# Moving VectorE's low part of the attention output to the head of the next step

## The chip, the core and the metric

The kernel runs on one core of a Trainium2 chip. A core has five engines that run their own instruction streams and meet at semaphores: the tensor engine (PE, with its weight load shown apart as PEld), VectorE (DVE), ScalarE (ACT), GpSimd (POOL) and SyncE (SP), which here only issues DMA transfers. The metric is the device time of one execution in microseconds (us). Before the change it was 1129.03 us, the median of three runs (1128.73 to 1129.77).

## The reference

The program is two layers of gated attention and feed-forward on x of 16 x 64 tokens with 512 channels, all in float32. The change lies in the third of the four sublayers, an attention with 32 query heads, 8 key and value heads of 128 channels, and rotary positions:

```
x = x + tanh(g_xattn[0]) * windowed_attention(layernorm(x), ctx)
x = x + tanh(g_ffn[0])   * base_plus_routed_lora(layernorm(x))
x = x + tanh(g_xattn[1]) * rotary_attention(layernorm(x), ctx, mask)   # the change is here
x = x + tanh(g_ffn[1])   * gated_ffn_with_4bit_weights(layernorm(x))

# rotary_attention
q = rope(query @ wq); k = rope(key @ wk); v = value @ wv      # 4 query heads share a k, v
attn = softmax(q @ k.T / sqrt(128) + mask)
out = (attn @ v) @ wo
```

## The kernel before

Every large matrix product is made of three passes, so that a fast format gives nearly float32: each operand is split into a high part (ACT copies it into the rounded format) and a low part (the value less the high part, by DVE or GpSimd), and PE does high x high, high x low and low x high (`three_passes`, L754 to L756).

The rotary attention is one software pipeline over tiles. A tile is one key/value head (8) and one block of 128 tokens (8), so there are 64 of them. Step n = `step_number(b, c)` runs from 0 to 66; each of the engines has its own `step` function that is called once for every step, and what an engine does in a step is done in the order written there. In step n:

- PE (L1613): turns the probabilities of tile n-2 (`turn`, L1586), does a projection of queries or keys for the slot to come (`project`), the output projection of tile n-3 (`project_out`), the weighted sum of tile n-2 (`weighted`, L1599), further projections, and the scores of tile n+1 (L1574). A slot is four steps; its five projections stand in the steps with n mod 4 = 0 (two, one ahead of `project_out` and one behind it), 1 (two, likewise) and 2 (one ahead of it, and the values' behind it). Where n mod 4 = 3 there is none, only `turn_v`.
- ACT (L1385): copies the turned probabilities (`turned`), does the exponentials of tile n (`exps`, L1370), the high part of a piece of the weights (`high_part`, L209), and `high_out` of tile n-2 (L1383), which writes `oh`, the high part of the weighted sum.
- DVE (L1476): the mask and minimum of tile n (`minimum`, L1444, L1449), for the dequantization of the last sublayer's weights `subtract_zeros` (L877), a rotary unit (`rotary`, L1433 to L1435), `add` of tile n-3 (L1470, which adds the projected tile to x), `low_out` of tile n-2 (L1465, `ol` = weighted sum - `oh`), `probabilities` of tile n (L1455, L1459), `multiply_scales` (L886), a second rotary unit, and `unpack_weights` (L867). Rotary units follow PE's projections. Dequantization goes on in the steps 1 to 43.
- GpSimd (L1304): the sums that end a rotary unit (L1297, L1301), the low part of a piece of the weights (`low_piece`, L214), and `gather_scales` (L858, a DMA that it issues).
- SP (L1266): loads the pieces of the weights and the packed words, and stores dequantized weights.

The waits that tie `low_out` to the rest are these. It waits for `oh` of its tile (`oh_ready`). `project_out` of a tile waits for the tile's `ol_ready`, and `weighted` of tile m waits for `ol_ready` of tile m-1, since both use the same two banks of PSUM. `low_out` reads those banks. The last steps (b = 3 with c from 12 on, so steps 60 to 66) have no projections left.

Of the kernel before, what the change touches and what calls it, by code (L numbers as in the profile page):

```python
# [33 lines left out]
TPH = HALF // P  # L34
# [827 lines left out]
def unpack_weights(dve, g, u):  # L862

    rows, cols = unit_shape(u)
    raw = g["qraw"][0:rows, u % 2, 0:cols]
    dve.wait_ge(g["q_landed"][u % 2], 16 * (u // 2 + 1))
    dve.tensor_scalar(raw, raw, g["nib"][0:rows, 0:1], 15, ALU.logical_shift_right, ALU.bitwise_and).then_inc(g["qn_ready"], 1)  # L867


def subtract_zeros(dve, g, u):  # L870

    rows, cols = unit_shape(u)
    dve.wait_ge(g["qn_ready"], u + 1)
    dve.wait_ge(g["sz_landed"][u % 2], 16 * (u // 2 + 1))
    if u >= 2:
        dve.wait_ge(g["w_stored"][u % 2], 16 * (u // 2))
    dve.tensor_tensor(g["dq"][0:rows, u % 2, 0:cols], g["qraw"][0:rows, u % 2, 0:cols], g["sz"][0:rows, u % 2, cols:2 * cols],  # L877
                      ALU.subtract).then_inc(g["q_used"], 1)


def multiply_scales(dve, g, u):

    rows, cols = unit_shape(u)
    w = g["dq"][0:rows, u % 2, 0:cols]
    dve.wait_ge(g["q_used"], u + 1)
    dve.tensor_tensor(w, w, g["sz"][0:rows, u % 2, 0:cols], ALU.mult).then_inc(g["w_ready"], 1)  # L886
# [250 lines left out]
def rotary_attention(nc, a, g):  # L1137
# [10 lines left out]
    PAIRS, SLOTS2, STEPS2 = NKV // 2, 2 * NHALF, 2 * NHALF * TPH  # L1148
# [8 lines left out]
    def projecting(c, last):  # L1157

        return not (last and c // TPH + 1 >= SLOTS2)

    def tile_exists(c, last):
        return c >= 0 and not (last and c >= STEPS2)
# [9 lines left out]
    def step_number(b, c):  # L1172
        return STEPS2 * b + c

    def unit_at(n):

        return n - 1 if 1 <= n <= Q_UNITS else None
    with ExitStack() as ctx:
# [60 lines left out]
        def by_batch(buf, c):  # L1239

            return buf[:, c % 2, :].rearrange("p (h k q) -> p k h q", h=GRP, k=BT)
# [178 lines left out]
        def _(dve):  # L1420
            def rotary(b, sl, p):

                r = NROT * sl + p
                count = NROT * SLOTS2 * b + r
                bank = ps[:, PROJ[BANK_OF[p]], :].rearrange("p (b t) -> p b t", t=C)
                dve.wait_ge(proj_done, count + 1)
                if r >= 2:
                    dve.wait_ge(rope_ready, count - 1)
                A = ra[:, r % 2, :].rearrange("p (b t) -> p b t", t=C)
                R_ = rb[:, r % 2, :].rearrange("p (b t) -> p b t", t=C)  # L1430
                nb = HALF // C
                hd = DK // 2
                dve.tensor_tensor(A, bank, cs[:, 0, :].unsqueeze(1).broadcast_to([P, nb, C]), ALU.mult)  # L1433
                dve.tensor_tensor(R_[0:hd], bank[hd:DK], cs[0:hd, 1, :].unsqueeze(1).broadcast_to([hd, nb, C]), ALU.mult)
                dve.tensor_tensor(R_[hd:DK], bank[0:hd], cs[hd:DK, 1, :].unsqueeze(1).broadcast_to([hd, nb, C]), ALU.mult)\  # L1435
                   .then_inc(rope_a, 1)

            def minimum(b, c):

                i, m = c % NT, step_number(b, c)  # L1440
                dve.wait_ge(sc_done, m + 1)
                if c >= 2:
                    dve.wait_ge(pr_ready, m - 1)
                dve.scalar_tensor_tensor(s[:, c % 2, :].rearrange("p (h k) -> p h k", h=HP),  # L1444
                                         ps[:, SC, 0:KEYS].rearrange("p (h k) -> p h k", h=HP), -SCALE,
                                         mask[:, i, :].unsqueeze(1).broadcast_to([P, HP, BT * C]), ALU.mult, ALU.subtract)\
                   .then_inc(masked, 1)
                dve.wait_ge(masked, m + 1)
                dve.tensor_reduce(mn[:, c % 2, :], s[:, c % 2, :].rearrange("p (u k) -> p u k", u=GROUPS), AX.X, ALU.min)\  # L1449
                   .then_inc(min_ready, 1)  # L1450

            def probabilities(b, c):
                m = step_number(b, c)
                dve.wait_ge(exp_ready, GROUPS * (m + 1))
                dve.reciprocal(rs[:, c % 2, :], sm[:, c % 2, :]).then_inc(rs_ready, 1)  # L1455
                dve.wait_ge(rs_ready, m + 1)
                if c >= 2:
                    dve.wait_ge(aT_done, m - 1)
                dve.tensor_tensor(pr[:, c % 2, :].rearrange("p (u k) -> p u k", u=GROUPS),  # L1459
                                  s[:, c % 2, :].rearrange("p (u k) -> p u k", u=GROUPS),  # L1460
                                  rs[:, c % 2, :].unsqueeze(2).broadcast_to([P, GROUPS, C]), ALU.mult).then_inc(pr_ready, 1)

            def low_out(b, c):
                dve.wait_ge(oh_ready, step_number(b, c) + 1)
                dve.tensor_tensor(by_batch(ol, c), weighted_sum, by_batch(oh, c).bitcast(F32), ALU.subtract).then_inc(ol_ready, 1)  # L1465

            def add(b, c, last):
                i, m = c % NT, step_number(b, c)
                dve.wait_ge(wo_done, m + 1)
                dve.scalar_tensor_tensor(x[:, i, :], ps[:, WO[c % 2], :], gate[:, 1:2], x[:, i, :], ALU.mult, ALU.add)\  # L1470
                   .then_inc(x_ready, 1)
                if last and c >= NT:
                    dve.wait_ge(x_ready, m + 1)
                    row_sums(dve, g, st, i)

            def step(b, c, last=False):  # L1476
                sl, j = c // TPH, c % TPH
                if tile_exists(c, last):
                    minimum(b, c)
                u = unit_at(step_number(b, c))  # L1480
                if u is not None:
                    subtract_zeros(dve, g, u)
                units = ROTARY_OF[j] if projecting(c, last) else ()
                for p in units[:1]:
                    rotary(b, sl + 1, p)
                if tile_exists(c - 3, last):
                    add(b, c - 3, last)
                if tile_exists(c - 2, last):
                    low_out(b, c - 2)
                if tile_exists(c, last):  # L1490
                    probabilities(b, c)
                if u is not None:
                    multiply_scales(dve, g, u)
                for p in units[1:]:
                    rotary(b, sl + 1, p)
                if u is not None and u + 1 < Q_UNITS:
                    unpack_weights(dve, g, u + 1)
# [14 lines left out]
            for c in range(HEAD):  # L1512
                step(0, c)
# [3 lines left out]
            for c in BODY:  # L1517
                step(PAIRS - 1, c, last=True)
# [442 lines left out]
```

## Time and profile before

| | |
|---|---|
| median of three runs | 1129.03 us |
| the profiled execution | 1129.77 us |
| its span | 1128.0 us |
| PE busy | 1022.8 us, 91% |
| PEld busy | 736.1 us, 65% |
| DVE busy | 787.3 us, 70% |
| ACT busy | 346.6 us, 31% |
| POOL busy | 458.5 us, 41% |

The span reaches from the first instruction to the last. The page cuts it into 40 equal slices of 28.2 us, and gives for each the busy share in tenths (9 is 90% or more) and the granted clock of PE in tenths of full speed:

```profile
PE   5688888787587999999999999999999978999998
DVE  4899988858757898888988888986666554232223
POOL 3566655645524553544435544443333103132121
PEclk8899989868788999999999999999999998999999
```

The rotary attention fills the slices 13 to 33. Rows of a timeline give the start in us from the span's start, the duration, the engine, the line and the operation, what it writes and reads, and in brackets how long the engine had been idle before it and who ended the idle time. Consecutive instructions of an engine can overlap by some hundredths of a us. Matmuls overlap each other more, so that their starts tell their pace.

### The profile page before, as it was taken

What the parts mean: (1) busy time and instruction counts of PE and PEld (TensorE: products, weight loads), DVE (VectorE), ACT (ScalarE), POOL (GpSimd) and SP (SyncE); (2) the same over time, 40 slices, a digit from 0 to 9 for tenths busy, and PEclk for the clock granted to TensorE, in tenths of its full rate; (3) what the DMA queues carried; (4) which work ended last, traced back from release to release, by engine and by line L of the source; (5) the groups of instructions that cost most, each with busy time, mean ns of one, the idle gap of its engine ahead of it and who ended that gap; (6) DMA issues with size and microseconds to landing.
All of it is one profiled execution on the core that took longest, in us unless ns stands there. A gap on an engine that the chain in (4) does not pass through costs nothing. (4 is left out here: it accounts for less than half of the span.)

```text
span 1128.0 us, 13349 instructions
## 1 busy us (share of the span) xinstructions
PE 1022.8 (91%) x4696; PEld 736.1 (65%) x4696; DVE 787.3 (70%) x1251; ACT 346.6 (31%) x926; POOL 458.5 (41%) x296
## 2 busy tenths in 40 slices
PE   5688888787587999999999999999999978999998
PEld 2333333345356777777777777777777756888787
DVE  4899988858757898888988888986666554232223
ACT  3333333213202333443333424334243323222121
POOL 3566655645524553544435544443333103132121
PEclk8899989868788999999999999999999998999999
DMA  7000000000230333443333434531010006120001
GB/s 268 1 1 0 1 1 1 1 0 20 60 92 17 120 121 98 122 154 96 100 119 122 156 110 140 177 99 47 26 41 1 1 1 184 47 57 15 1 0 75
DMA packets 60962, 75.91 MB, mean 67 GB/s; under 512 B 8444, under 2 KB 44068, under 8 KB 60888
## 3 DMA queue, kind: packets, MB, share of 16 engines
q1 hardware_dynamic: 56032, 57.66, 16.2%
q0 software_dynamic: 4144, 17.04, 4.7%
q8 instruction: 38, 0.62, 0.2%
q10 hardware_dynamic: 720, 0.36, 0.1%
q14 instruction: 28, 0.23, 0.1%
HBM read 64.37 MB, written 10.68 MB: 67 GB/s over the span
## 5 line engine op out<-in xcount | busy, mean ns | idle before, releaser
L1301 POOL TENSOR_TENSOR shared<-shared 128x512 f32<-128x512 f32 x64 | 84.0, 1312 | 178.9 <-DVE shared L1435 178.8
L1370 ACT ACTIVATE c_xn<-c_xn,c_mn 128x64 f32<-128x64 f32 x256 | 86.0, 337 | 151.8 <-DVE c_mn L1449 151.8
L754 PE MATMUL ps<-woh,oh 128*128 128x512 f32 x256 | 103.8, 405 | 5.5 <-DVE ol L1465 5.5
L754 PE MATMUL ps<-xh,wqh 128*128 128x512 f32 x256 | 106.6, 416 | 0.4 <-DVE shared L1435 0.4
L756 PE MATMUL ps<-woh,ol 128*128 128x512 f32 x256 | 101.4, 396 | 0.0
L755 PE MATMUL ps<-wol,oh 128*128 128x512 f32 x256 | 101.1, 395 | 0.0
L756 PE MATMUL ps<-xh,wql 128*128 128x512 f32 x256 | 100.5, 393 | 0.0
L755 PE MATMUL ps<-xl,wqh 128*128 128x512 f32 x256 | 99.9, 390 | 0.0
L540 DVE TENSOR_TENSOR r<-ps,vpad 128x512 f32<-128x512 f32 x128 | 79.4, 683 | 27.9 <-PE ps L629 27.9
L372 POOL TENSOR_TENSOR r<-r 128x1024 f32<-128x1024 f32 x32 | 77.1, 2410 | 50.8 <-DVE r L540 50.8
L1433 DVE TENSOR_TENSOR shared<-ps,cs 128x512 f32<-128x512 f32 x80 | 54.9, 686 | 36.1 <-PE ps L756 36.1
L1470 DVE SCALAR_TENSOR_TENSOR x<-ps,gate,x 128x512 f32<-128x512 f32 x64 | 48.0, 750 | 40.5 <-PE ps L756 39.7
L1574 PEld LDWEIGHTS ps<-shared 128*128 128x128 f32 x512 | 66.3, 193 | 9.3 <-issue 5.8
L754 PE MATMUL ps<-xh,wh 128*128 128x512 f32 (+1 forms) x176 | 68.7, 390 | 1.0 <-POOL wl L1723 1.0
L1574 PE MATMUL ps<-shared 128*128 128x64 f32 x512 | 65.3, 271 | 4.2 <-POOL shared L1301 3.6
L756 PE MATMUL ps<-xh,wl 128*128 128x512 f32 (+1 forms) x176 | 68.5, 389 | 0.0
L755 PE MATMUL ps<-xl,wh 128*128 128x512 f32 (+1 forms) x176 | 68.5, 389 | 0.0
L1459 DVE TENSOR_TENSOR c_xn<-c_xn,c_rs 128x256 f32<-128x256 f32 x64 | 61.6, 962 | 2.2
L1723 POOL TENSOR_TENSOR wl<-wf,wh 128x512 fp32r<-128x512 f32 (+1 forms) x22 | 28.6, 1320 | 82.8 <-ACT wh L1733 82.8
L1465 DVE TENSOR_TENSOR ol<-ps,oh 128x512 fp32r<-128x512 f32 x64 | 44.0, 688 | 25.6 <-ACT oh L1383 25.6
L1383 ACT ACTIVATE oh<-ps 128x512 fp32r<-128x512 f32 x64 | 38.0, 593 | 75.0 <-PE ps L1599 75.0
L629 PE MATMUL ps<-turned,spread 128*128 128x512 f32 x128 | 54.3, 507 | 7.4 <-DVE r L540 5.9
(172 smaller groups left out, 2364.1 us busy)
## 6 DMA issues: line engine op xcount, KB each, us to landing
stage<-in_wq SPq DMA_DIRECT2D x16, 512.0 KB, 4.3
stage<-in_wo SPq DMA_DIRECT2D x16, 512.0 KB, 4.1
w_wide<-dq SPq DMA_DIRECT2D x32, 172.0 KB, 4.9
wf<-w_wide SPq DMA_DIRECT2D x20, 256.0 KB, 3.1
qraw<-in_gate_qweight SPq DMA_DIRECT2D x16, 172.0 KB, 4.1
qraw<-in_up_qweight SPq DMA_DIRECT2D x16, 172.0 KB, 3.8
qraw<-in_down_qweight SPq DMA_DIRECT2D x10, 256.0 KB, 4.6
w_down<-dq SPq DMA_DIRECT2D x10, 256.0 KB, 5.7
```

The source lines that it names most:

```text
L372: pool.tensor_tensor(r2[:, 2 * m:2 * m + 2, :], r[:, w:w + 2, :], r[:, w + GW:w + GW + 2, :], ALU.add).then_inc(rsum_ready, 1)
L540: dve.tensor_tensor(r[:, w, :], RING[(2 + n) % 3], vpad[:, i % 3, w:w + D], ALU.mult)\
L629: pe.matmul(RING[(2 + n) % 3], spread[:, w % GW, :], turned[:, w // GW, :], start=True, stop=True)\
L754: pe.matmul(dst, lh, rh, start=(first and c == 0), stop=False)
L755: pe.matmul(dst, lh, rl, start=False, stop=False)
L756: last = pe.matmul(dst, ll, rh, start=False, stop=(final and c == chunks - 1))
L1301: pool.tensor_tensor(qT[:, h * TPH:(h + 1) * TPH, :, p - 1, :], turn(ra), turn(rb), ALU.add)\
L1370: act.activation(part, part, ACT.Exp, scale=-1.0, bias=mn[:, c % 2, u:u + 1], accum_out=sm[:, c % 2, u:u + 1]).then_inc(exp_ready, 1)
L1433: dve.tensor_tensor(A, bank, cs[:, 0, :].unsqueeze(1).broadcast_to([P, nb, C]), ALU.mult)
L1459: dve.tensor_tensor(pr[:, c % 2, :].rearrange("p (u k) -> p u k", u=GROUPS), s[:, c % 2, :].rearrange("p (u k) -> p u k", u=GROUPS), rs[:, ...
L1470: dve.scalar_tensor_tensor(x[:, i, :], ps[:, WO[c % 2], :], gate[:, 1:2], x[:, i, :], ALU.mult, ALU.add)\
L1574: last = pe.matmul(dst[:, u * C:(u + 1) * C], qT[:, i, k, 2 * hp:2 * hp + 2, :].rearrange("p h t -> p (h t)"), kT[:, i * P + k * C:i * P + ...
```

## The change

On DVE, `low_out` of a tile leaves its place between `add` and `probabilities` and goes to the first place of the next step. In the last four-step slot and behind it (`early`, c from 12 on with b = 3) it keeps its old place; step 60, the first of these, does one at either place.

```diff
--- before.py
+++ after.py
@@ -1475,6 +1475,10 @@
 
             def step(b, c, last=False):
                 sl, j = c // TPH, c % TPH
+
+                early = last and c >= STEPS2 - TPH
+                if tile_exists(c - 3, last) and not (last and c > STEPS2 - TPH):
+                    low_out(b, c - 3)
                 if tile_exists(c, last):
                     minimum(b, c)
                 u = unit_at(step_number(b, c))
@@ -1485,7 +1489,7 @@
                     rotary(b, sl + 1, p)
                 if tile_exists(c - 3, last):
                     add(b, c - 3, last)
-                if tile_exists(c - 2, last):
+                if early and tile_exists(c - 2, last):
                     low_out(b, c - 2)
                 if tile_exists(c, last):
                     probabilities(b, c)
```

No instruction is added or taken away (1046 rows on DVE in both). How DVE's stream moves, first where step 2 goes over into step 3 (n mod 4 = 2, no second rotary unit; `ol` is the low part, `c_rs` and the second `c_xn` the probabilities, `dq` and `qraw` the dequantization). Before:

```order
L1465 TENSOR_TENSOR ol<-ps,oh 128x2x4x64
L1455 RECIPROCAL c_rs<-c_sm 128x4
L1459 TENSOR_TENSOR c_xn<-c_xn,c_rs 128x256
L886 TENSOR_TENSOR dq<-dq,sz 128x344
L867 TENSOR_SCALAR qraw<-qraw,nib 128x344
L1444 SCALAR_TENSOR_TENSOR c_xn<-ps,mask 128x256
```

and after:

```order
L1455 RECIPROCAL c_rs<-c_sm 128x4
L1459 TENSOR_TENSOR c_xn<-c_xn,c_rs 128x256
L886 TENSOR_TENSOR dq<-dq,sz 128x344
L867 TENSOR_SCALAR qraw<-qraw,nib 128x344
L1465 TENSOR_TENSOR ol<-ps,oh 128x2x4x64
L1444 SCALAR_TENSOR_TENSOR c_xn<-ps,mask 128x256
```

L1465 has gone behind the probabilities, L886 and L867, and stands right ahead of the mask L1444 of the next step. The second place is DVE at the end of step 4 and the start of step 5, where a second rotary unit (`shared`, L1433 to L1435) lies between. Before:

```order
L1470 SCALAR_TENSOR_TENSOR x<-ps,gate,x 128x512
L1465 TENSOR_TENSOR ol<-ps,oh 128x2x4x64
L1455 RECIPROCAL c_rs<-c_sm 128x4
L1459 TENSOR_TENSOR c_xn<-c_xn,c_rs 128x256
L886 TENSOR_TENSOR dq<-dq,sz 128x344
L1433 TENSOR_TENSOR shared<-ps,cs 128x512
L1434 TENSOR_TENSOR shared<-ps,cs 64x512
L1435 TENSOR_TENSOR shared<-ps,cs 64x512
L867 TENSOR_SCALAR qraw<-qraw,nib 128x344
L1444 SCALAR_TENSOR_TENSOR c_xn<-ps,mask 128x256
```

and after:

```order
L1470 SCALAR_TENSOR_TENSOR x<-ps,gate,x 128x512
L1455 RECIPROCAL c_rs<-c_sm 128x4
L1459 TENSOR_TENSOR c_xn<-c_xn,c_rs 128x256
L886 TENSOR_TENSOR dq<-dq,sz 128x344
L1433 TENSOR_TENSOR shared<-ps,cs 128x512
L1434 TENSOR_TENSOR shared<-ps,cs 64x512
L1435 TENSOR_TENSOR shared<-ps,cs 64x512
L867 TENSOR_SCALAR qraw<-qraw,nib 128x344
L1465 TENSOR_TENSOR ol<-ps,oh 128x2x4x64
L1444 SCALAR_TENSOR_TENSOR c_xn<-ps,mask 128x256
```

L1465 now also stands behind the whole rotary unit. The third place is DVE in the steps 59 and 60, where the old place comes back (L678 takes the sums for the next norm). Before:

```order
L678 BN_STATS stats<-x 128x6
L1465 TENSOR_TENSOR ol<-ps,oh 128x2x4x64
L1455 RECIPROCAL c_rs<-c_sm 128x4
L1459 TENSOR_TENSOR c_xn<-c_xn,c_rs 128x256
L1444 SCALAR_TENSOR_TENSOR c_xn<-ps,mask 128x256
L1449 TENSOR_REDUCE c_mn<-c_xn 128x4
L1470 SCALAR_TENSOR_TENSOR x<-ps,gate,x 128x512
L678 BN_STATS stats<-x 128x6
```

and after:

```order
L678 BN_STATS stats<-x 128x6
L1455 RECIPROCAL c_rs<-c_sm 128x4
L1459 TENSOR_TENSOR c_xn<-c_xn,c_rs 128x256
L1465 TENSOR_TENSOR ol<-ps,oh 128x2x4x64
L1444 SCALAR_TENSOR_TENSOR c_xn<-ps,mask 128x256
L1449 TENSOR_REDUCE c_mn<-c_xn 128x4
L1470 SCALAR_TENSOR_TENSOR x<-ps,gate,x 128x512
L678 BN_STATS stats<-x 128x6
```

Only tile 57's L1465 has moved there, behind L1455 and L1459; from the next tile on the streams are alike.

## Rows read from the trace of the kernel before

**Rows 1.** Busy time by window: busy us (instructions) of each engine, clock, DMA.

```profile
390.00:890.00 500.00, 499.41 (x2514) 392.02 (x2513) 402.98 (x673) 181.70 (x631) 215.03 (x150) 1.00 0.31 100
```

**Rows 2.** Waits, 390 to 890 us: who <- whom: us, times, longest.

```profile
DVE ol L1465 <- ACT oh L1383: 25.4, 39, 1.8
...
PE ps L1574 <- DVE c_xn L1444: 0.6, 1, 0.6
```

**Rows 3.** Timeline of DVE, steps 26 and 27: start, us, engine, line.

```profile
593.60 1.52 DVE L867 TENSOR_SCALAR qraw<-qraw,nib 128x344 int32<-128x344 int32 x1
...
595.05 0.41 DVE L1444 SCALAR_TENSOR_TENSOR c_xn<-ps,mask 128x256 f32<-128x256 f32 x1
...
598.70 0.75 DVE L1470 SCALAR_TENSOR_TENSOR x<-ps,gate,x 128x512 f32<-128x512 f32 x1
599.38 0.69 DVE L1465 TENSOR_TENSOR ol<-ps,oh 128x512 fp32r<-128x512 f32 x1
...
600.19 2.52 DVE L1459 TENSOR_TENSOR c_xn<-c_xn,c_rs 128x256 f32<-128x256 f32 x1
...
603.37 0.41 DVE L1444 SCALAR_TENSOR_TENSOR c_xn<-ps,mask 128x256 f32<-128x256 f32 x1
```

**Rows 4.** Timeline of PE, same steps, where the output projections start.

```profile
595.10 0.39 PE L754 MATMUL ps<-woh,oh 128*128 128x512 f32 x1
...
602.49 0.48 PE L754 MATMUL ps<-woh,oh 128*128 128x512 f32 x1
```

**Rows 5.** Timeline of DVE, steps 2 and 3.

```profile
386.00 0.69 DVE L1465 TENSOR_TENSOR ol<-ps,oh 128x512 fp32r<-128x512 f32 x1 [0.19 <-ACT oh L1383]
...
390.81 0.40 DVE L867 TENSOR_SCALAR qraw<-qraw,nib 128x344 int32<-128x344 int32 x1 [0.33 <-DMA qraw<-in_gate_qweight]
391.12 0.42 DVE L1444 SCALAR_TENSOR_TENSOR c_xn<-ps,mask 128x256 f32<-128x256 f32 x1
```

**Rows 6.** Timeline of PE, step 3.

```profile
386.83 0.47 PE L754 MATMUL ps<-woh,oh 128*128 128x512 f32 x1 [0.85 <-DVE ol L1465]
...
391.68 0.52 PE L1574 MATMUL ps<-shared 128*128 128x64 f32 x3 [0.59 <-DVE c_xn L1444]
```

**Rows 7.** Timeline of GpSimd (POOL), steps 25 and 26.

```profile
593.65 1.28 POOL L1301 TENSOR_TENSOR shared<-shared 128x512 f32<-128x512 f32 x1 [4.16 <-DVE shared L1435]
594.89 1.40 POOL L214 TENSOR_TENSOR wkvl<-stage,wkvh 128x512 fp32r<-128x512 f32 x1
...
598.75 1.30 POOL L1301 TENSOR_TENSOR shared<-shared 128x512 f32<-128x512 f32 x1 [1.25 <-DVE shared L1435]
600.00 2.42 POOL L214 TENSOR_TENSOR wql<-stage,wqh 128x1024 fp32r<-128x1024 f32 x1
```

**Rows 8.** Timeline of DVE, masks of steps 7 and 43.

```profile
425.60 0.41 DVE L1444 SCALAR_TENSOR_TENSOR c_xn<-ps,mask 128x256 f32<-128x256 f32 x1
...
747.74 0.48 DVE L867 TENSOR_SCALAR qraw<-qraw,nib 96x512 int32<-96x512 int32 x1 [1.08 <-DMA qraw<-in_down_qweight]
748.14 0.41 DVE L1444 SCALAR_TENSOR_TENSOR c_xn<-ps,mask 128x256 f32<-128x256 f32 x1
```

**Rows 9.** Timeline of PE, output projections of tiles 4 and 40.

```profile
423.62 0.48 PE L754 MATMUL ps<-woh,oh 128*128 128x512 f32 x1
...
745.58 0.48 PE L754 MATMUL ps<-woh,oh 128*128 128x512 f32 x1
```

**Rows 10.** Timeline of PE, the idle time ahead of the first scores.

```profile
361.62 1.94 PE L1574 MATMUL ps<-shared 128*128 128x64 f32 x8 [3.62 <-POOL shared L1301]
```

**Rows 11.** Busy time by window, with the granted clock (PEclk).

```profile
358.00:364.00 6.00, 2.38 (x11) 2.31 (x11) 3.97 (x5) 0.00 (x0) 4.55 (x4) 0.72 0.01 3
364.00:370.00 6.00, 6.00 (x21) 4.77 (x20) 2.12 (x5) 1.43 (x8) 4.42 (x3) 0.71 0.55 175
914.00:920.00 6.00, 4.08 (x18) 2.68 (x18) 3.30 (x7) 1.11 (x3) 0.00 (x0) 1.00 0.00 0
```

**Rows 12.** Timeline of DVE, step 59.

```profile
893.16 0.67 DVE L1465 TENSOR_TENSOR ol<-ps,oh 128x512 fp32r<-128x512 f32 x1
```

## The prediction

> **What bounds the kernel now.** I read the page's busy shares first: the tensor engine (PE) leads. Then the stage that the edit touches, by a window from 390 to 890 us: PE is busy for 499.4 of 500 us, at a granted clock of 1.00, VectorE (DVE) for 403 [rows 1]. The waits of the same window say why DVE idles: 25.4 us until ScalarE has written `oh`. PE itself waits for DVE in a single place there, 0.6 us [rows 2]. So PE sets the end of this stage, everything else is hidden behind it, and the edit can win next to nothing in it; what it can do is make PE wait.
>
> Names for what follows: step n (0 to 66), phase n mod 4. In step n, DVE does the mask and minimum of tile n, a rotary unit in phases 0 to 2, `add` of tile n-3, `low_out` of tile n-2, the probabilities of tile n, the scales, a second rotary unit in phases 0 and 1, and `unpack`. PE's output projection of tile t, in step t+3, waits for that tile's `low_out`. The edit moves `low_out` of tile t from the middle of step t+2 to the head of step t+3. Nothing is added or removed; the question is one of lateness: when does DVE reach the head of step t+3, and when does PE want that tile?
>
> **How late DVE is.** The first instruction of DVE's step is the mask (L1444), the place where the moved instruction now stands. In the typical steps 26 and 27 it starts at 595.05 and 603.37 [rows 3], while PE starts the projections of the tiles three back at 595.10 and 602.49 [rows 4], with no wait, as `low_out` was done a few us earlier. With `low_out` at the head, it starts where the mask started, and PE starts its projection after its 0.69 us plus the handover; in the first step it was 386.00 to 386.83, 0.83 together [rows 5, 6]. I take 0.75, since in that instance PE was also coming out of an idle stretch. The stall is then (mask start + 0.75 - projection start): 0.70 and 1.63 us here. DVE does not simply catch up by the saved wait, for these reasons:
> - Phases 1 and 2. The step before ends with a rotary unit that waits for PE's own projection anyway, so whatever DVE saves earlier goes into that wait. After the unit comes `unpack`, L867. It took 1.52 us against some 0.4 when free, since GpSimd's rotary sum held the port from 593.65 [rows 3, 7]. The delay is anchored to PE and comes back after every stall.
> - Phase 3. The step before has no second rotary unit, but its probabilities (L1459) take 2.52 us from 600.19, ending with GpSimd's 2.42 us weight subtraction from 600.00 [rows 3, 7]; the mask follows at 603.37. Removing `low_out` (599.38) lets L1459 start 0.6 us earlier, but the same `low_out` work has been put in at the head of that step, so it starts about when it did.
> - Phase 0. The step before has no rotary unit on DVE at all, while PE has a whole projection to do ahead of the one that waits: no stall.
>
> **The sum.** For every tile whose step still has dequantization on DVE (tiles 0 to 43) I subtract the two starts.
> 1. Tile 0: the mask of step 3 starts at 391.12, after an `unpack` whose data came by DMA at 390.81 [rows 5]; PE's projection began at 386.83 [rows 6]. Stall 391.12 + 0.75 - 386.83 = 5.0. PE's recorded 0.59 before its scores at 391.68 [rows 6] goes. Net 4.4.
> 2. Phase 1, tiles 2, 6, ... 42 (11 of them): 0.6, 0, 0.7, 0.7, 0.7, 0.7, 0, 0.8, 0.1, 1.1, 0. In the first and the 1.1 DVE was late by its own queue, which a stall heals in part; I take 4.7 for 5.4. The zeros are steps in which `unpack` got in ahead of GpSimd.
> 3. Phases 2 and 3 together. In phase 3 DVE does not wait for PE, so the 0.7 us stall of phase 2 is contained in the difference of phase 3, and only the latter counts. Ten tiles, 4 to 40: 2.7, 1.7, 1.8, 1.6, 2.7, 1.6, 2.8, 2.8, 3.3, 3.3 (first: mask 425.60, projection 423.62; last: 748.14 and 745.58 [rows 8, 9]), together 24.3. In the tiles 8, 16, 24, 32, 40 `unpack` waits for a load or nearly so (1.08 us at 747.74 [rows 8]); in the others L1459 may pass before the 2.4 us subtraction takes hold, which saves a part of 0.4 us each. I take 22.
> 4. The tail: steps from 60 on keep the old place, and tiles from 44 on have a DVE that is early. Only tile 57 moves behind L1455 and L1459 of step 59, which is on the path: `low_out` started at 893.16, right behind L678, without idle time [rows 12], and goes some 0.55 later (L1455 and L1459 take 0.17 and 0.4). 0.5.
> 5. The clock. It fell after PE had been idle for 3.62 us before 361.62 [rows 10]: 0.72 and 0.71 of full over the next two windows of 6 us [rows 11], which is (0.28 + 0.29) x 6 = 3.4 us of full-clock time, of which PE used about 2.9. In the tail, with idle gaps of 1 to 2 us in every step, it stays at 1.00 [rows 11]. Tile 0's stall (5 us, over 0.8 that were there) is longer than 3.62: 2.9. Six stalls of 2.0 to 2.8 us (tiles 4, 20, 28, 32, 36, 40) lie between the two: 0 to 6 x 2.9 = 17; I take 4, nearer to the tail's rows.
> Sum: 4.4 + 4.7 + 22 + 0.5 + 2.9 + 4 = 38.5 us. The profiled execution was 1129.77 us (1.8 outside its span of 1128.0), so 1168.3, and 0.7 less against the median of 1129.03: 1167 to 1168. Forecast 1167 us, 3.4% slower. Its own range: item 3 by its full 24.3 or by 18 if more passes GpSimd, item 2 between 3 and 7 (all or fewer `unpack` caught), item 5 between 0 and 17: 1156 to 1182.
>
> What is gained back: nothing behind it. The gate and up stage starts when this one ends.
>
> **What a held port means.** L1459 ran for 2.52 us and ended 0.3 us after GpSimd's subtraction [rows 3, 7]. L867, which had been waiting since 593.60, got through at 595.12 between two GpSimd instructions, while the second already shows as started at 594.89 [rows 3, 7].
> The Trainium skill (SBUF — State Buffer, "Who interferes with whom") says that a VectorE instruction with two SBUF inputs and a GpSimd one that reads SBUF exclude each other, and that the one that issues first holds the shared pair for the whole instruction; the trace agrees with the length and the end of both waits.
> For the changed kernel this is the open point: L1459 would now already be waiting when GpSimd's sum ends (about 0.9 us after the rotary unit, the sum ends at 1.35) and gets through as L867 did. Then L886 and L867 follow directly on it. If GpSimd's subtraction goes in between, they wait for its 2.4 us and nothing is won (my forecast); if DVE keeps the port, they pass too.
>
> **Rivals.**
> - A, DVE keeps the port (0.2). Then phase 3 of the tiles 4, 12, 20, 28, 36 shrinks from 13.3 (their five entries) to the 0.7 of phase 2 in four of them, 2.8: 10.5 less, and some 2 of item 5 go. The other five tiles stay, since `unpack` there starts at the landing of its data, as at 747.74 [rows 8], or shortly behind it. 38.5 - 12.5 = 26: about 1155 us. For it: DVE's instructions follow each other with an overlap of 0.07 us (598.70 + 0.75 against 599.38, rows 3). Against: GpSimd is waiting when L1459 ends.
> - B, the clock (0.1). Each of the six long stalls, and some of 1.6, lets it fall: 17 or more in place of 4, 1182 to 1190. For it: rows 10; against: the tail.
> - C, faster (0.03). DVE no longer waits for `oh` (25.4 us, rows 2), and if this brings it to the head of the next step at least 0.75 us ahead of PE's projection in every phase, `low_out` costs nothing and the two recorded PE waits of the first steps (0.85 and 0.59, rows 6) go: 1127.6. It decides from a lead of 0.75 us; the rows show a lead of 0.05 and a lag of 0.88 (rows 3 against 4), and the saved wait is used up ahead of a rotary unit. Speaks for it only that the early phase 0 has room.
> - D, nothing (0.04). The stalls of PE are short and hidden, since its instructions are queued: within 0.2%. Against it: 499.4 of 500 us busy leaves nothing to hide in.
>
> **Chances.** Forecast 0.63, A 0.2, B 0.1, C 0.03, D 0.04. Slower by over 0.2% (about what can be told from no change here) 0.94, within 0.04, faster 0.02. The range for 8 in 10 takes in A and the lower part of B: 1148 to 1183.
>
> **What would show it.** In the changed kernel's rows: PE's idle time ahead of the output projection (L754 with woh, oh), released by DVE's `ol`, grows to about 30 us; the idle time of DVE ahead of `ol` falls from 25 to near nothing outside the tail; the mask rows of phases 1 and 2 come 0.6 behind the `ol` row and that one 1.5 behind the rotary unit. PE's busy time between 390 and 890 falls by 5 to 6%. Item 1 is right if PE idles 5 to 6 us before about 392; item 5 by the granted clock just after it. If L886 in phase 2 runs unhindered and `ol` starts about 2.4 us earlier than the forecast, it is A. The prediction is wrong as a whole if DVE reaches the head of its step ahead of PE: then PE shows no wait for `ol`.

## The result and the profile after

The changed kernel took 1170.41 us (median of 4 runs, 1168.65 to 1170.88), the kernel before 1128.88 (four runs, 1128.52 to 1129.77): a ratio of 1.036, interval 1.035 to 1.038, slower by 41.5 us. The forecast was 1167 in a range of 1148 to 1183. The profiled executions took 1171.48 and 1129.77 us; their spans are 1169.7 and 1128.0 us.

From the changed kernel's page, the busy time of each engine (share, instructions), and one group of instructions (busy us, mean ns of one, idle time of the engine ahead of it and its releaser):

```profile
PE 1037.1 (89%) x4696; PEld 741.4 (63%) x4696; DVE 796.0 (68%) x1251; ACT 349.8 (30%) x926; POOL 457.7 (39%) x296
...
L754 PE MATMUL ps<-woh,oh 128*128 128x512 f32 x256 | 108.8, 425 | 32.9 <-DVE ol L1465 28.1
```

The work is the same; what is new is that PE stands for 28.1 us in front of the output projection until `low_out` has written `ol`; before it was 5.5.

Waits of the changed kernel, 390 to 890 us, as in [rows 2] (who <- whom: us, times, longest); the lines of PE and of DVE come from separate lists:

```profile
DVE shared L1433 <- PE ps L756: 58.1, 41, 2.3
DVE x L1470 <- PE ps L756: 46.9, 34, 4.4
...
PE ps L754 <- DVE ol L1465: 23.0, 22, 6.1
PE ps L754 <- issue: 4.8, 5, 1.2
```

and the same two lines of DVE in the kernel before:

```profile
DVE shared L1433 <- PE ps L756: 30.6, 37, 1.7
...
DVE x L1470 <- PE ps L756: 21.2, 25, 2.2
```

DVE won nothing that the end would show: its waits for PE before the rotary unit and before `add` grew from 51.8 to 105.0 us, by more than the 25.4 that it no longer waits for `oh`.

The longest line of [rows 2], `ol` waiting for ScalarE's `oh` (25.4 us), has no counterpart: the operand is there long before DVE gets to it. Where PE had one wait of 0.6 us it now has 22 for `ol`, one of them 6.1 us, and five short ones that the view books under issue although they lie at the same instruction.

Busy time by window, as in [rows 1] and [rows 11] (PE, PEld, DVE, ACT, POOL, then granted clock, DMA share, GB/s):

```profile
390.00:890.00 500.00, 476.30 (x2318) 367.26 (x2318) 386.57 (x629) 172.06 (x583) 205.08 (x144) 0.98 0.31 100
...
385.00:391.00 6.00, 0.83 (x8) 0.59 (x7) 5.39 (x5) 1.55 (x4) 4.99 (x4) 0.72 0.68 211
391.00:397.00 6.00, 5.09 (x12) 3.84 (x12) 1.94 (x5) 2.38 (x9) 2.42 (x2) 0.50 0.47 155
...
510.00:516.00 6.00, 5.55 (x19) 4.00 (x20) 2.43 (x7) 1.69 (x9) 0.73 (x1) 0.72 0.74 234
```

PE's 499.4 of 500 us have become 476.3, and the clock, 1.00 in this stage before, falls to 0.50 at the first stall and again for shorter times later on.

Timeline of DVE in the changed kernel, end of step 25 to the start of step 27, the same place in the program as [rows 3]:

```profile
617.17 1.53 DVE L867 TENSOR_SCALAR qraw<-qraw,nib 128x344 int32<-128x344 int32 x1
618.62 0.68 DVE L1465 TENSOR_TENSOR ol<-ps,oh 128x512 fp32r<-128x512 f32 x1
619.23 0.41 DVE L1444 SCALAR_TENSOR_TENSOR c_xn<-ps,mask 128x256 f32<-128x256 f32 x1
...
622.58 0.75 DVE L1470 SCALAR_TENSOR_TENSOR x<-ps,gate,x 128x512 f32<-128x512 f32 x1
...
623.45 0.75 DVE L1459 TENSOR_TENSOR c_xn<-c_xn,c_rs 128x256 f32<-128x256 f32 x1
624.12 2.73 DVE L886 TENSOR_TENSOR dq<-dq,sz 128x344 f32<-128x344 f32 x1
626.78 0.39 DVE L867 TENSOR_SCALAR qraw<-qraw,nib 128x344 int32<-128x344 int32 x1
627.09 0.68 DVE L1465 TENSOR_TENSOR ol<-ps,oh 128x512 fp32r<-128x512 f32 x1
```

GpSimd (POOL) over the same stretch, the counterpart of [rows 7]; in brackets the idle time ahead and its releaser:

```profile
617.22 1.29 POOL L1301 TENSOR_TENSOR shared<-shared 128x512 f32<-128x512 f32 x1 [4.66 <-DVE shared L1435]
618.46 1.39 POOL L214 TENSOR_TENSOR wkvl<-stage,wkvh 128x512 fp32r<-128x512 f32 x1
...
622.63 1.28 POOL L1301 TENSOR_TENSOR shared<-shared 128x512 f32<-128x512 f32 x1 [1.67 <-DVE shared L1435]
623.88 2.60 POOL L214 TENSOR_TENSOR wql<-stage,wqh 128x1024 fp32r<-128x1024 f32 x1
```

And PE where output projections start; the third and fourth row belong to the stretch just shown:

```profile
391.91 0.77 PE L754 MATMUL ps<-woh,oh 128*128 128x512 f32 x1 [6.08 <-DVE ol L1465]
...
433.73 0.50 PE L754 MATMUL ps<-woh,oh 128*128 128x512 f32 x1 [1.52 <-DVE ol L1465]
...
619.36 0.50 PE L754 MATMUL ps<-woh,oh 128*128 128x512 f32 x1 [0.53 <-DVE ol L1465]
...
627.87 0.47 PE L754 MATMUL ps<-woh,oh 128*128 128x512 f32 x1 [0.79 <-issue]
```

Read the three together. Step 26 (phase 2): the unit's last product is ready, GpSimd's sum runs from 617.22 to 618.51, `unpack` (L867) needs 1.53 us beside it, `low_out` starts at its end, PE gets going 0.74 us behind that start. Step 27 (phase 3): `add` at 622.58, the probabilities pass in 0.75 us, but GpSimd's subtraction has begun at 623.88, and the scales (L886) end at 626.85, 0.37 us behind it. `low_out` follows, and PE starts 0.78 behind its start. `low_out` takes 0.68 us in all of this; what makes it late is the two short instructions that were put ahead of it. Beside GpSimd they take 1.1 and 2.2 us more than alone (L867 0.4 alone, L886 0.5), which is called "held" below.

To find where the 41.7 us between the spans arise, I subtract, for every tile, the start of its output projection in the kernel before from that in the changed one. Wherever the difference grows from one tile to the next, time is lost:

| where | forecast, us | measured, us |
|---|---|---|
| tiles 0 and 1: the stall of step 3 and the clock behind it | 4.4 + 2.9 | 5.1 + 1.8 |
| phase 1, tiles 2 to 42 | 4.7 | 4.2 (six of 0.6 to 0.8, five of nothing) |
| phases 2 and 3, tiles 3 to 40 | 22 (24.3 by its list) | 24.1 (7.8 in phase 2, 16.3 in phase 3) |
| later falls of the clock, tiles 13, 21, 29, 37 | 4 | 6.1 (1.4 to 1.6 each) |
| tile 57 | 0.5 | 0.5 |
| sum | 38.5 | 41.7 |

The later falls of the clock are counted at the tile behind the one that waits. Between tiles 41 and 56, and in the tail from step 60 on, nothing is lost or won.

### The profile page after: what moved, and what is told of

It reads as the page before. It is cut to its first block and busy times, and to the rows that moved or that the text cites. A ratio compares the mean times of both kernels' runs of the same rounds, so it can differ in the third digit from the quotient of the medians.

```text
span 1169.7 us, 13349 instructions
## 1 busy us (share of the span) xinstructions
PE 1037.1 (89%) x4696; PEld 741.4 (63%) x4696; DVE 796.0 (68%) x1251; ACT 349.8 (30%) x926; POOL 457.7 (39%) x296
## 5 line engine op out<-in xcount | busy, mean ns | idle before, releaser
L754 PE MATMUL ps<-woh,oh 128*128 128x512 f32 x256 | 108.8, 425 | 32.9 <-DVE ol L1465 28.1
L754 PE MATMUL ps<-xh,wqh 128*128 128x512 f32 x256 | 106.6, 416 | 0.4 <-DVE shared L1435 0.4
L756 PE MATMUL ps<-woh,ol 128*128 128x512 f32 x256 | 104.7, 409 | 0.0
L755 PE MATMUL ps<-wol,oh 128*128 128x512 f32 x256 | 104.3, 408 | 0.0
L1433 DVE TENSOR_TENSOR shared<-ps,cs 128x512 f32<-128x512 f32 x80 | 54.9, 687 | 70.6 <-PE ps L756 70.6
L754 PEld LDWEIGHTS ps<-woh,oh 128*128 128x128 f32 x256 | 50.1, 196 | 54.1 <-DVE ol L1465 31.8
L754 PE MATMUL ps<-xh,wh 128*128 128x512 f32 (+1 forms) x176 | 68.7, 390 | 1.0 <-POOL wl L1727 1.0
L754 PEld LDWEIGHTS ps<-xh,wqh 128*128 128x128 f32 x256 | 48.1, 188 | 18.2 <-issue 8.6
```

What stands on the lines that cost most here:

```text
L754: pe.matmul(dst, lh, rh, start=(first and c == 0), stop=False)
L755: pe.matmul(dst, lh, rl, start=False, stop=False)
L756: last = pe.matmul(dst, ll, rh, start=False, stop=(final and c == chunks - 1))
```

## Experiments

All start from the kernel before. The first five move `low_out` for some of the tiles only, by a condition on the tile's number t, and otherwise leave it in the middle of the step:

```diff
+moved = lambda t: t % 4 == 0 and 4 <= t <= 40
+if tile_exists(c - 3, last) and moved(step_number(b, c - 3)):
+    low_out(b, c - 3)
 if tile_exists(c, last):
     minimum(b, c)
...
-if tile_exists(c - 2, last):
+if tile_exists(c - 2, last) and not moved(step_number(b, c - 2)):
     low_out(b, c - 2)
```

In the profiled executions of the first four runs PE comes to the output projection of tile 0 by 1.3 to 3.0 us earlier than in that of the kernel before, ahead of everything that was moved. The differences of starts given below leave this out, so that their sum can lie above the measured difference by about as much.

**Phase 3 alone** (the condition shown).

> Only the ten tiles 4, 8, ... 40 have low_out at the head of the next step; the others keep the old place. Theory L (lateness: PE stalls by the mask's start + 0.75 - projection start, and phase 2's stall is contained in phase 3's): the ten stalls stay nearly whole though the phase 2 tiles are not moved, 20 to 24 us, less some 0.3 each since L1459 starts earlier, and come in single pieces of 1.5 to 3 us, after which the clock falls in at least four places at 1.5 us each: +26 to +32 us over the kernel before, 1158 on the median. Theory E (every moved low_out costs the same, 41.5 us over 58 moved tiles, 0.72 each): +7 us. Theory S (the stalls add up by phase as in the changed kernel's trace, phase 3 alone 16.3 without tile 0, and 6 of clock): +22 us.

Measured: 1158.40 us against 1129.09, ratio 1.027 (1.024 to 1.029), +29.3. Its waits from 390 to 890 us:

```profile
PE ps L754 <- DVE ol L1465: 11.6, 5, 2.8
...
PE ps L754 <- issue: 8.0, 5, 2.4
```

and one of its windows, with the granted clock (0.51) behind the busy times:

```profile
576.00:582.00 6.00, 5.17 (x12) 3.80 (x12) 1.96 (x5) 1.44 (x8) 0.97 (x1) 0.51 0.70 234
```

Ten waits in front of L754, 19.6 us together; the ten tiles cost 22.1 us by the difference of starts (2.1, 1.5, 2.6, 1.5, 2.5, 1.5, 2.6, 2.0, 3.1, 2.7). The clock adds 10.2 more: five falls, two of them twice as long as the others (0.51 over a whole window, 2.8 us lost; the others 1.5). That is 32.2 together, against 28.8 by which the span is longer, with PE 3.0 us early at tile 0. So phase 3 is the bulk of the loss, and on its own each stall there is longer than in the changed kernel.

**Phase 2 alone.** Only the condition differs:

```diff
-moved = lambda t: t % 4 == 0 and 4 <= t <= 40
+moved = lambda t: t % 4 == 3 and t <= 57
```

> Only the tiles 3, 7, ... 55 (n mod 4 = 3, used by PE in phase 2) are moved. Theory L: 0.7 to 0.8 for each of tiles 3 to 39 whose unpack is caught by GpSimd's rotary sum (7 to 10 of them), nothing later, no fall of the clock: +5 to +8 us. Theory E: 14 x 0.72 = +10 us. If phase 3 is really contained in a common difference, this and the phase 3 run together cost more than the 24 us that both cost in the changed kernel.

Measured: 1136.28 against 1129.09, ratio 1.007 (1.005 to 1.009). Ten tiles lose 0.7 to 0.8 us each, 7.1 together, and the tile behind each of them another 0.1, so 8.2, with no fall of the clock. With phase 3 alone (22.1) that makes 30.3, and in the changed kernel both together cost 24.1: a stall of phase 2 has already delayed PE when DVE is late in phase 3. This is the containment that item 3 of the prediction assumed, and three quarters of it are there (6.2 of 8.2).

**Phase 1 alone.**

```diff
-moved = lambda t: t % 4 == 0 and 4 <= t <= 40
+moved = lambda t: t % 4 == 2 and t <= 57
```

> Only the tiles 2, 6, ... 54 (n mod 4 = 2, used by PE in phase 1) are moved. Theory L: the changed kernel's stalls in this phase, 4 to 5 us, nothing on top, no fall of the clock: +4 to +5 us. Theory E: 14 x 0.72 = +10 us.

Measured: 1135.30 against 1129.09, ratio 1.007 (1.005 to 1.009). The tiles of phase 1 lose 5.6 us: seven about 0.7, two 0.3. The tiles behind them lose 0.1 each, 0.9 together. This is more than the 4 to 5 expected: tiles 14, 22 and 30 stall here and not in the changed kernel.

**Phase 0, and everything from tile 44 on.** The part that was to cost nothing but tile 57.

```diff
-moved = lambda t: t % 4 == 0 and 4 <= t <= 40
+moved = lambda t: t % 4 == 1 and t <= 57 or 44 <= t <= 57
```

> Moved are the tiles 1, 5, ... 57 (used by PE in phase 0) and all of 44 to 57, 25 in all. Theory L: no PE wait in phase 0 and none behind the dequantization, 0.5 us at tile 57 alone: +0.5 us, 0.05%, same. Theory E: 25 x 0.72 = +18 us. A theory that the removed oh wait gives time back: up to 1 us faster.

Measured: 1133.41 against 1129.09, ratio 1.004 (1.003 to 1.006): +4.3 and not +0.5, a miss. PE in this kernel, the projection of tile 1:

```profile
395.08 0.50 PE L754 MATMUL ps<-woh,oh 128*128 128x512 f32 x1 [2.01 <-DVE ol L1465]
```

and what stands ahead of its `low_out` on DVE, with GpSimd beside it:

```profile
391.80 2.63 DVE L867 TENSOR_SCALAR qraw<-qraw,nib 128x344 int32<-128x344 int32 x1
...
391.81 2.42 POOL L214 TENSOR_TENSOR wql<-stage,wqh 128x1024 fp32r<-128x1024 f32 x1 [2.69 <-ACT wqh L209]
```

Tile 1 waits 2.0 us, and the clock falls just behind it (0.75 in the window from 396 to 402), which costs 1.5 more. The tiles 33 and 37 lose 0.3 each, tile 57 0.5, and 44 to 56 nothing. "Phase 0: no stall" was thus too broad: there is no rotary unit in the step ahead, but there is an `unpack`, and at step 3 it is held by GpSimd's subtraction. It did not show in the changed kernel: there PE and GpSimd come later by the stall of tile 0, the subtraction starts at 395.05, and the `unpack` of step 3, at 399.05, takes 0.39 us.

**Tile 0 alone.**

```diff
-moved = lambda t: t % 4 == 0 and 4 <= t <= 40
+moved = lambda t: t == 0
```

> Only tile 0's low_out is moved. Theory L: PE stalls 5.1 us, its later wait of 0.6 goes, and the clock falls for about 10 us as in the changed kernel: +6 to +7.5 us over the kernel before. If the clock part is not caused by this stall, +4.4 us. Theory E (0.72 per moved tile): +0.7 us.

Measured: 1135.00 against 1128.05, ratio 1.006 (1.004 to 1.008). Windows of this kernel around the stall:

```profile
386.00:392.00 6.00, 0.00 (x0) 0.00 (x0) 5.36 (x5) 0.58 (x2) 4.50 (x3) 0.64 0.85 261
392.00:398.00 6.00, 5.96 (x16) 4.31 (x16) 1.53 (x4) 2.38 (x9) 2.41 (x1) 0.51 0.30 104
```

A single instruction moved once, and PE does nothing in six microseconds, then goes on at half its clock. 5.2 us at tile 0 and 1.7 at tile 1: 6.9, near the forecast (7.3). DVE ahead of this `low_out`, and GpSimd:

```profile
385.92 3.91 DVE L1459 TENSOR_TENSOR c_xn<-c_xn,c_rs 128x256 f32<-128x256 f32 x1
...
390.90 0.40 DVE L867 TENSOR_SCALAR qraw<-qraw,nib 128x344 int32<-128x344 int32 x1 [0.64 <-DMA qraw<-in_gate_qweight]
...
387.20 2.35 POOL L214 TENSOR_TENSOR wql<-stage,wqh 128x1024 fp32r<-128x1024 f32 x1
```

Most of it is the probabilities (L1459), 3.91 us in place of 0.4, which end 0.28 us behind GpSimd's subtraction. The wait of `unpack` for its data adds 0.64 and isn't needed for the stall: in the kernel with the narrowed subtraction below (not narrowed yet at step 2) it doesn't wait at all, L1459 and L886 take 4.0 us between them, and tile 0 loses 5.5. And the next two places, where no `unpack` stands ahead of `low_out`, lose 4.5 and 4.4 us at the tiles 0 and 1.

The five parts alone make 54 us, the changed kernel has 41.5. Most of the difference lies in three places: the overlap of phases 2 and 3 (6.2), the clock (10.2 for phase 3 alone, 6.1 in the changed kernel) and tile 1 (3.5 and nothing).

**Another place: behind the probabilities, same step.** If DVE's order itself were the fault, any later place would cost.

```diff
-if tile_exists(c - 2, last):
-    low_out(b, c - 2)
-if tile_exists(c, last):
-    probabilities(b, c)
+if tile_exists(c, last):
+    probabilities(b, c)
+if tile_exists(c - 2, last):
+    low_out(b, c - 2)
```

(Steps from 60 on keep the old order.)

> low_out of tile n-2 stays in step n and goes only behind the probabilities of tile n (L1455, L1459), ahead of L886, the second rotary unit and unpack; the last steps from 60 on keep the old order. This is the same removal of the wait for oh ahead of the probabilities, without crossing a step. Theory L: low_out ends 0.6 to 2.5 us later than before, still ahead of PE's projection except in the phase 3 tiles with a late L1459 (it would end near 603.4 where PE starts at 602.5): 0 to +8 us, and tile 0 about +3 (L1459 took 3.2 us there). Theory W (anything that takes the wait for oh out of DVE's stream costs or wins the same): +41 us like the changed kernel, or a gain.

Measured: 1134.41 against 1128.05, ratio 1.006 (1.004 to 1.007). DVE and PE at the first two output projections:

```profile
385.68 3.90 DVE L1459 TENSOR_TENSOR c_xn<-c_xn,c_rs 128x256 f32<-128x256 f32 x1
389.51 0.68 DVE L1465 TENSOR_TENSOR ol<-ps,oh 128x512 fp32r<-128x512 f32 x1
...
390.33 0.77 PE L754 MATMUL ps<-woh,oh 128*128 128x512 f32 x1 [4.71 <-DVE ol L1465]
```

The probabilities take 3.90 us here, where 0.4 is their free time, and `low_out` and PE wait behind them. With the clock that is 4.5 of the 6.3 us that this kernel loses by the difference of starts (the rest: 1.1 at tile 28, where L1459 takes 3.92 us in the same way, 0.2 at 40, 0.5 at 57). For the other tiles before 44 being later by L1455 and L1459 costs nothing, even where L1459 is held: PE's projection comes later still.

**Still later: behind the second rotary unit, ahead of `unpack`.** This takes `unpack`, and only it, from ahead of `low_out`.

```diff
+moved = lambda t: t <= 57
-if tile_exists(c - 2, last):
+if tile_exists(c - 2, last) and not moved(step_number(b, c - 2)):
     low_out(b, c - 2)
...
 for p in units[1:]:
     rotary(b, sl + 1, p)
+if tile_exists(c - 2, last) and moved(step_number(b, c - 2)):
+    low_out(b, c - 2)
 if u is not None and u + 1 < Q_UNITS:
     unpack_weights(dve, g, u + 1)
```

> low_out of tile n-2 stands in step n behind the second rotary unit but ahead of unpack (L867), one instruction earlier than in the changed kernel. Theory L: in phases 1 and 2 it no longer waits for GpSimd's rotary sum and PE's stalls there (4.2 and 7.8 us) go; in phase 3 it still stands behind L886, which GpSimd's weight subtraction holds: PE's total of phases 2 and 3 stays near 24 less 0.3 for each of ten tiles, in larger single pieces, and the clock falls at least as often; tile 0 as before less 0.7. Together +32 to +37 us, 1163 on the median. A theory in which unpack's delay alone makes the loss: under +12 us.

Measured: 1157.47 against 1128.05, ratio 1.026 (1.025 to 1.028). DVE of this kernel at the end of step 26:

```profile
616.90 2.73 DVE L886 TENSOR_TENSOR dq<-dq,sz 128x344 f32<-128x344 f32 x1
619.55 0.68 DVE L1465 TENSOR_TENSOR ol<-ps,oh 128x512 fp32r<-128x512 f32 x1
```

All stalls of phases 1 and 2 are gone, as expected: there it was `unpack`, held by GpSimd's rotary sum, and nothing else. Phase 3 keeps its stalls, 18.6 us over ten tiles, since L886 still stands ahead of `low_out` with 2.73 us; 21 were expected. The total, 29.4 us, lies below the +32 to +37 expected: the clock falls three times (4.6 us) where four or more were expected, and the tiles 0 and 1 cost 4.4 in place of 6.2.

**GpSimd's hold taken away.** The changed place (by the condition `t <= 57`), and from the third key and value head on the subtraction of GpSimd covers 8 of the elements of its last axis only. Part of the low halves of the query, key and value weights is not computed there.

```diff
+lo, st, hi = piece_view(g, odd, piece, "l"), stage_view(g, piece), piece_view(g, odd, piece, "h").bitcast(F32)
+if piece_number(pair, odd, piece) >= 2 * PIECES:
+    lo, st, hi = lo[:, :, 0:8], st[:, :, 0:8], hi[:, :, 0:8]
-pool.tensor_tensor(piece_view(g, odd, piece, "l"), stage_view(g, piece),
-                   piece_view(g, odd, piece, "h").bitcast(F32), ALU.subtract).then_inc(g["low_ready"], 1)
+pool.tensor_tensor(lo, st, hi, ALU.subtract).then_inc(g["low_ready"], 1)
```

> The changed kernel, but from the third key/value head on GpSimd's weight subtraction (L214) covers 8 columns of each group in place of all of them, so it is done in well under a us; this leaves the low parts of those weights out of the result. Theory L: it is GpSimd's 2.4 us hold that makes phase 3 late, so from tile 8 on PE's stalls of phase 3 (1.1 to 2.3 each, 14.4 together) and the four later falls of the clock (6.1) go, while phases 1 and 2 keep 0.7 to 0.8 for each caught unpack, since the rotary sum is as it was: 41.7 - 14.4 - 6.1 = +21 us over the kernel before, 1150. If unpack's data come no earlier, as I had assumed for tiles 8, 16, 24, 32, 40, 1 to 1.5 us stay at each of these: +27. Theory T (DVE is late by its own work, not by the port): no change from 1170.

Measured: 1153.17 against 1128.76, ratio 1.022 (1.020 to 1.024). DVE at the end of step 26, and GpSimd (line numbers are higher by 2, GpSimd's by 3):

```profile
616.70 0.75 DVE L1461 TENSOR_TENSOR c_xn<-c_xn,c_rs 128x256 f32<-128x256 f32 x1
617.37 0.56 DVE L888 TENSOR_TENSOR dq<-dq,sz 128x344 f32<-128x344 f32 x1
...
618.17 0.68 DVE L1467 TENSOR_TENSOR ol<-ps,oh 128x512 fp32r<-128x512 f32 x1
...
617.12 0.44 POOL L217 TENSOR_TENSOR wql<-stage,wqh 128x32 fp32r<-128x32 f32 x1
```

The scales take 0.56 us in place of 2.73, and `low_out` starts 1.5 us behind the start of the probabilities where it was 3.6. Of phase 3's losses from tile 8 on only 0.5 us at tile 40 and 0.1 at the others is left, and no later fall of the clock. Phases 1 and 2, whose hold is the rotary sum that this kernel keeps, still lose 5.5 and 7.3. The sum of the differences is 23.6 us, the time 24.4 above before. +21 was forecast for GpSimd's subtraction as the cause, and no change from 1170 us if DVE were late by its own work; what lies above 21 is tile 4 (1.9), which comes ahead of the narrowing, and phase 1, a little larger than in the changed kernel.

**The same narrowed subtraction without the move.** The same low halves are not computed.

> Control for the run above: the kernel before with the same narrowed subtraction (the same low parts left out). PE has no idle time there to win back: within 0.2% of the kernel before. If it is faster, that much of the narrowed changed kernel's gain is not the port's.

Measured: 1128.42 against 1128.76, ratio 1.000 (0.999 to 1.001). In the old order the subtraction costs nothing; it costs through what waits behind a held instruction.

**The consumer's side: wait for `ol` only where it is used.** DVE keeps the old order. PE starts the output projection as soon as `oh` is there, does the 8 matmuls that need it alone, then waits for `ol` and does the last 4.

```diff
-pe.wait_ge(ol_ready, m + 1)
+pe.wait_ge(oh_ready, m + 1)
...
-three_passes(...)
+for h in range(GRP):
+    pe.matmul(dst, oh[:, c % 2, h * P:(h + 1) * P], woh[:, head % 2, h, :], start=(h == 0), stop=False)
+    pe.matmul(dst, oh[:, c % 2, h * P:(h + 1) * P], wol[:, head % 2, h, :], start=False, stop=False)
+pe.wait_ge(ol_ready, m + 1)
+for h in range(GRP):
+    last = pe.matmul(dst, ol[:, c % 2, h * P:(h + 1) * P], woh[:, head % 2, h, :], start=False, stop=(h == GRP - 1))
+last.then_inc(wo_done, 1)
```

> The kernel before, with the old order on DVE; only PE's output projection is changed: it waits for oh and does its eight matmuls with oh first, then waits for ol and does the four with ol (the sum's order within the tile changes). Theory L: where PE is saturated nothing changes; PE's recorded waits for ol (5.5 us: 0.85 at tile 0, the rest in the tail, tiles 57 to 63) shrink by what low_out takes, 0.7 to 0.8 each at most: -3 to -5 us, 0.3 to 0.4% faster. If oh's own time sets the tail, 0.

Measured: 1123.69 against 1128.05, ratio 0.9964 (0.995 to 0.998): faster than both kernels. The waits of PE from 886 to 945 us, first the kernel before:

```profile
PE ps L754 <- DVE ol L1465: 4.7, 6, 1.5
```

and this kernel:

```profile
PE ps L1611 <- ACT oh L1383: 1.4, 3, 0.7
```

In the tail, where PE had waited six times for `ol`, it waits three times and shortly for `oh`, and not for `ol` at all. By the difference of starts the tiles 57 to 63 win 4.3 us of 4.6 in the whole trace; -3 to -5 was expected. In the stage itself the new order of the matmuls changes no start by more than 0.13 us.

**The same split under the moved `low_out`.** The edit of this last kernel, with the moved place (`t <= 57`).

> The changed kernel with the output projection split as in the run on the kernel before: eight matmuls with oh, which need no low_out, and only then the wait for ol. They give PE 1.87 us of work. Theory L: every lateness is reduced by 1.87: phases 1 and 2 (0.7 to 0.8) cost nothing, phase 3's totals for tiles 4 to 40 (2.7, 1.8, 2.7, 1.8, 2.7, 1.8, 2.7, 2.4, 3.2, 2.5) leave 5.6 us, tile 0 some 3.2 and its clock 1.7 to 2.9, no other fall of the clock, and the tail wins its 4: +6 to +8 us over the kernel before, 1136. If the loss is not lateness against this wait, the changed kernel less 4: 1166.

Measured: 1136.15 against 1128.76, ratio 1.007 (1.005 to 1.008). PE's waits from 390 to 890 us:

```profile
PE ps L1618 <- DVE ol L1465: 6.6, 7, 3.5
```

L1618 is the first of the last 4 matmuls. Of 27.8 us of waits in front of the projection 6.6 are left, 3.5 of them at tile 0; the time is within the +6 to +8 us expected. The same late DVE order that costs 41.5 us in the changed kernel costs 12.5 here, against the split kernel with the old order (1123.69). So the loss is lateness at this one wait, with what the clock adds: give the consumer the work that doesn't need the late operand, and most of it goes.

## Why the prediction was right, and where it missed

- **What bounds the stage**: right. PE lost 23.1 of its 499.4 busy us, and DVE won no time that the end would show. The forecast of 5 to 6% less busy time was a little high: 4.6%.
- **Where DVE gets to the head of its step**: right in its two mechanisms. `unpack` takes 1.5 us in phases 1 and 2 (617.17) and was shown to be the only cause there, since the place ahead of it has no stalls in them; phase 3 is late by GpSimd's subtraction, shown by narrowing it. The handover of 0.75 us was 0.74 and 0.78.
- **Item 1** (4.4, and 2.9 of item 5): 5.1 and 1.8, 6.9 in place of 7.3. Tile 0 alone gave the same. The size was right; the reason given for the late mask was the smaller part. `unpack` waited for its data for only 0.33 us [rows 5]; what had made DVE late there was already this row of the kernel before:

```profile
386.80 3.24 DVE L1459 TENSOR_TENSOR c_xn<-c_xn,c_rs 128x256 f32<-128x256 f32 x1
```

- **Item 2** (4.7): 4.2, a sum that came near partly by luck. Which tiles stall was missed for five of eleven: 14, 22 and 30 were to cost 0.7 or 0.8 each and cost nothing, 26 and 34 were to cost 0 and 0.1 and cost 0.7 and 0.8. Each of the three that cost nothing stands right behind a fall of the clock (tiles 13, 21, 29), and they do stall when phase 1 is moved alone, without a fall. That the slower PE hides them is likely and not shown.
- **Item 3** (22 for 24.3): 24.1. The reduction for tiles in which the probabilities would pass was not needed: they pass, but L886 is caught in their place, so that no part of it comes back. Three of its entries were mis-sized and balance each other: tile 12 cost 2.7 with its phase 2 stall and not 1.8; the tiles 32 and 40 2.4 and 2.5 and not 2.8 and 3.3.
- **Item 4** (0.5): 0.5, in all five kernels that moved tile 57 and left PE's projection whole.
- **Item 5, the later falls of the clock** (4): 6.1, and as near as that only by two errors of opposite sign. The price of a short fall was put at 2.9 us, from the one fall in the old trace; it is 1.5. And 4 us at that price was little more than one fall, where there were four. I had looked to six stalls of 2.0 to 2.8 us for it; what preceded the four falls were recorded idle times of 1.5 to 2.0.
- **"Phase 0: no stall"**: wrong as a statement on its own. The step ahead has no rotary unit, but its `unpack` can be held too (2.63 us at 391.80); alone tile 1 costs 3.5 us with its clock. Harmless for the sum, since this `unpack` runs free behind the stall of tile 0.
- **Rival A** (DVE keeps the port): the half of it that the rows supported came true, L1459 passes in 0.75 us; but GpSimd's next instruction goes in before L886, which takes 2.73 us and ends with it. The Trainium skill (SBUF — State Buffer, "Who interferes with whom") says that whoever issues first holds the shared port pair for its whole instruction. The trace agrees: L886, issued behind the start of the subtraction at 623.88, ends 0.37 us after it. That DVE, once it waits, gets through between two GpSimd instructions, as the prediction has it, is no rule: L1459 does so in ten steps of the changed kernel, but in step 2 of both kernels it waits through GpSimd's sum and its subtraction. Nor is L867, which reads one tensor, a case of two SBUF inputs; that it is held all the same is this trace's own measurement (1.53 us against 0.4).
- **Rival B**: did not come. Four falls at 1.5 us cost 6.1 and not 17, and none followed at the tiles 4, 32 and 40, which had been counted among the six.
- **Rivals C and D**: DVE is indeed freed of its wait for `oh` (25.4 us gone), and waits for PE instead, ahead of the rotary unit and `add`. And PE's stalls are not hidden: its 27.8 us of recorded waits in the stage stand in the time.

## What to carry to other kernels

Before an instruction is moved, subtract two times in the trace of the kernel as it is: when its engine reaches the new place, and when the consumer starts without waiting. Count among what then stands ahead of it the longest time that those instructions take beside a busy GpSimd, not their free time, and look at the first steps one by one: the longest stall, 6.08 us, came there. Where an operand is late by nature, the better edit is at the consumer: start with the part that doesn't need it and wait in the middle. And the losses of edits that touch neighbouring steps didn't add here: 24.1 us for phases 2 and 3 together, nearer to the larger alone (22.1) than to the sum (30.3).

## What was not expected of the hardware

The clock of PE fell behind quite short waits, and not behind all of one length. Two more rows of the changed kernel at the start of output projections, beside the one at 433.73 above:

```profile
510.45 0.74 PE L754 MATMUL ps<-woh,oh 128*128 128x512 f32 x1 [1.52 <-DVE ol L1465]
...
746.41 0.79 PE L754 MATMUL ps<-woh,oh 128*128 128x512 f32 x1 [1.99 <-DVE ol L1465]
```

and one of the kernel with phase 3 alone, at tile 36:

```profile
734.64 0.50 PE L754 MATMUL ps<-woh,oh 128*128 128x512 f32 x1 [2.83 <-DVE ol L1465]
```

After 1.52 us of idle time the matmul at 433.73 takes 0.50 us, and the clock stays at 1.00 in the window from 432 to 438; after the same 1.52 the one at 510.45 takes 0.74, at the lower of the two clocks (1.2 and not 2.4 GHz), as does the one behind 1.99 us at 746. Behind the waits of 1.52 at 589 and 667 the first matmul still takes 0.52 and 0.50, and the fall comes within the next microsecond (0.72 in the window). And the longest single wait of phase 3, 2.83 us, was followed by none: 1.00 from 734 to 740. In the tail of the kernel before, idle times of 1 to 2 us in every step leave it at 1.00 [rows 11]. One such fall costs 1.4 to 1.6 us here, and 2.8 in two places of the kernel with phase 3 alone. Why one of two equal waits brings it down and the other doesn't isn't settled by these runs.

The second is GpSimd's turn between two instructions of DVE that follow each other without a gap: L1459 passes in 0.75 us, and L886 behind it, which waits at 2.73 us, has lost the port to an instruction of GpSimd that started at 623.88, ahead of its own 624.12. At step 2, and at tile 28 of the kernel with `low_out` behind the probabilities, it is L1459 itself that waits 3.9 us through two instructions of GpSimd. What decides the turn isn't shown. L1459 passed when it had started 0.82 us behind the start of GpSimd's sum (623.45 against 622.63) and, in step 2 of the kernel with the narrowed subtraction, 0.16 us behind (387.33 against 387.17); it waited through when it had started 0.69 us behind (386.80 against 386.11, in the kernel before).
